# Scan and pipeline of a two-layer block on eight cores: another order of key loads, PSUM banks, evictions and the third norm

**Profiler page.** The page is one execution under the profiler, slowest core; times in us unless marked ns, Lnnn a source line. Parts: engine busy times, 40 slices in busy tenths (PEclk is TensorE's granted clock), DMA queues, the critical chain, the costliest instruction groups (busy, mean ns, idle before and its releaser), DMA issues.

```text
span 2501.4 us, 58063 instructions; the slowest of 8 cores (2474.5 to 2501.4 us)
## 1 busy us (share of the span) xinstructions
PE 2084.9 (83%) x22280; PEld 1233.9 (49%) x22280; DVE 1478.7 (59%) x1893; ACT 1442.3 (58%) x1917; POOL 315.2 (13%) x200
## 2 busy tenths in 40 slices
PE   2699946888887887867789999977899999999997
PEld 2344414555555665654566666653444444444443
DVE  2489975666766776745555555544555555555552
ACT  5567755777777777856677777752333333333331
POOL 0000002322421313211122222111000000000000
PEclk9999968788788888868999999988999999999998
DMA  7941123456555446396676666675122122122121
GB/s 173 190 139 73 71 81 82 129 150 174 139 147 157 125 141 180 108 257 217 211 238 213 211 215 215 201 251 190 34 70 58 43 68 60 43 64 55 26 51 34
DMA packets 223546, 330.26 MB, mean 132 GB/s; under 512 B 146992, under 2 KB 160688, under 8 KB 215216
## 3 DMA queue, kind: packets, MB, share of 16 engines
q1 hardware_dynamic: 202736, 212.18, 29.0%
q0 software_dynamic: 13632, 64.04, 10.4%
q10 hardware_dynamic: 6912, 50.33, 6.2%
HBM read 260.17 MB, written 84.21 MB: 138 GB/s over the span
## 4 chain that ended last, share of the span: by engine, by line
PE 52%; DVE 21%; issue 10%; DMA 8%; ACT 7%; SPq 2%; DVEq 0%; ACTq 0%; POOL 0%; POOLq 0%
PE banks L2121 9%; PE banks L2108 8%; DVE cv_sb L479 8%; PE banks L745 6%; PE banks L769 6%; PE banks L1416 6%; DMA zone_sb<-s_k 3%; PE banks L1475 2%; DMA xt_sb<-xtok 2%; PE banks L1505 2%; DMA s_q<-post_sb 1%; PE banks L1430 1%; ACT g_sb L2199 1%; PE banks L754 1%; DVE var_sb L1747 1%
## 5 line engine op out<-in xcount | busy, mean ns | idle before, releaser
L2108 PE MATMUL banks<-gw_sb,xqT_sb 128*128 128x512 fp8e4 x1024 | 243.3, 381 | 18.8 <-ACT g_sb L2199 17.7
L2108 PE MATMUL banks<-wgu_sb,xqT_sb 128*128 128x512 fp8e4 x1024 | 241.9, 379 | 0.0
L479 DVE SCALAR_TENSOR_TENSOR cv_sb<-pre_sb,convs_sb,cv_sb 128x2048 f32<-128x2048 f32 x96 | 225.7, 2351 | 22.7 <-ACT cv_sb L381 13.0
L2288 DVE SCALAR_TENSOR_TENSOR zone_sb<-banks,xs_sb,g_sb 128x512 bf16<-128x512 f32 x128 | 94.6, 748 | 190.0 <-ACT g_sb L2199 81.5
L2199 ACT ACTIVATE g_sb<-banks,xs_sb 128x512 bf16<-128x512 f32 x128 | 84.8, 686 | 181.1 <-PE banks L2108 139.3
L694 POOL TENSOR_TENSOR zone_sb<-e_sb,c_strict_sb 128x2048 f32<-128x2048 f32 x16 | 72.1, 4507 | 781.0 <-ACT e_sb L966 781.0
L2108 PEld LDWEIGHTS banks<-gw_sb,xqT_sb 128*128 128x128 bf16 x1024 | 97.9, 98 | 138.9 <-issue 29.5
L2108 PEld LDWEIGHTS banks<-wgu_sb,xqT_sb 128*128 128x128 bf16 x1024 | 100.3, 98 | 120.9 <-issue 0.3
L769 PE MATMUL banks<-gw_sb,zone_sb 128*128 128x512 bf16 x512 | 154.8, 458 | 5.3 <-DVE vb_sb L1097 5.1
L1050 DVE TENSOR_TENSOR pl_sb<-pl_sb,banks 128x512 bf16<-128x512 bf16 x128 | 84.7, 681 | 80.8 <-PE banks L745 80.2
L2121 PE MATMUL banks<-wm_sb,hT_sb 128*128 128x512 fp8e4 x512 | 118.5, 386 | 7.6 <-DMA hT_sb<-zone_sb 7.6
(11 more groups left out here) (287 smaller groups left out, 4370.8 us busy)
## 6 DMA issues: line engine op xcount, KB each, us to landing
wf_sb<-wg ACTq DMA_DIRECT2D x16, 1024.0 KB, 6.4
wf_sb<-wu ACTq DMA_DIRECT2D x16, 1024.0 KB, 6.6
wf_sb<-wd ACTq DMA_DIRECT2D x16, 1024.0 KB, 7.1
wr_sb<-wg SPq DMA_DIRECT2D x32, 512.0 KB, 4.7
wr_sb<-wu SPq DMA_DIRECT2D x32, 512.0 KB, 5.1
wr_sb<-wd SPq DMA_DIRECT2D x32, 512.0 KB, 4.9
xt_sb<-xtok SPq DMA_DIRECT2D x16, 512.0 KB, 6.8
s_v<-post_sb SPq DMA_DIRECT2D x16, 512.0 KB, 2.6
```

Source lines behind the costliest of these rows:

```text
L479: V.scalar_tensor_tensor(cv, pre[:, i:i + T], convs_t[:, jj * 4 + i:jj * 4 + i + 1], cv, OP.mult, OP.add).then_inc(*ve.done("cv", jj))
L2108: mm = T_.matmul(pb[bank], xqT_t[c % 2][:, k * 128:(k + 1) * 128], t[:, o:o + 512], start=(k == 0), stop=(k == NCH - 1))
```

**Old kernel.**

| | us |
|---|---|
| time, median of 3 runs | 2523.65 (2507.64 to 2544.08) |
| time of the profiled execution | 2502.94 |
| its span on the slowest core (others from 2474.5) | 2501.4 |
| TensorE busy | 2084.9 (83%) |
| VectorE busy | 1478.7 (59%) |
| ScalarE busy | 1442.3 (58%) |
| GpSimd busy | 315.2 (13%) |

**Computes.**

```python
q, k, v = (silu(causal_conv(x @ w.T)) for w in (q_w, k_w, v_w))   # x: rms-normed, 16 heads
beta = sigmoid(x @ b_w.T); g = -exp(A_log) * softplus(x @ a_w.T + dt_bias)
k = k - mean(k); q = q * rsqrt(sum(q * q)) / 8; k = k * rsqrt(sum(k * k))
def step(S, qt, kt, vt, bt, gt):              # S: 64 x 128 per head
    S = S * exp(gt)
    v_new = (vt - kt @ S) * bt
    S = S + outer(kt, v_new)
    return S, qt @ S
o = rmsnorm(o) * silu(x @ g_w.T)
x = layernorm(x + (o @ o_proj_w.T) @ out_proj_w.T)
x = layernorm(x + ternary_ffn(hadamard, 4-bit activations))       # its output's norm forms "x3"
x = layernorm(x + local_attention(x, window 257))
x = layernorm(x + bitlinear_ffn(x))                               # 8-bit activations, ternary weights
```

**Modification.** In the scan, the key rows' load is issued ahead of the loads of the next chunk's decay rows and gate input; TensorE starts the four exponent banks, then forms the keys' two banks, then finishes the exponents, and the ring of banks follows that order; GpSimd's masked product waits for the keys-times-beta product; VectorE instead of ScalarE empties Y; the three sum pieces of a step stand at earlier places of ScalarE's order; the state's part of the four output banks is formed before the parts that need U. In the pipeline, VectorE forms x3 ahead of the next chunk's head sums, and ScalarE copies x2f ahead of the next chunk's squares.

```diff
-                  ... "Y": "act", ...
+                  ... "Y": "dve", ...
-        f = [("kc", a, i) for i in (0, 1)] + [("E", a, i) for i in range(4)] if pre else []
+        f = [("E", a, i) for i in range(4)] + [("kc", a, i) for i in (0, 1)] if pre else []
 ps_sync:
+            if 0 <= a < NT:
+                ...
+                if a >= 2:
+                    Y.wait_ge(*pe("kc", a - 2, 1))
+                Y.dma_start(out=kr0_t[b], in_=s_k[:, :, cs]).then_inc(*ld_k0[b].done(a))
             if 0 <= d < NT:
...
                 if d >= 2:
                     Y.wait_ge(*pe("G", d - 2, 3))
                 Y.dma_start(out=xnb_t[b], in_=s_xn[:, d, :, :]).then_inc(*ld_xn[b].done(d))
-            if 0 <= a < NT:
-                ... (the same load)
 ps_pool:
                 G.wait_ge(*ac("e", a))
+                G.wait_ge(*ve("kb", a))
 ps_tensor:
-        def decays(a):
+        def decays_and_keys(a):
             for i in range(4):
                 bank_free(T_, "E", a, i)
                 T_.matmul(bank("E", a, i), idb, ramp..., start=True, stop=False)
+            T_.wait_ge(*ld_k0[a % 2](a))
+            for i in (0, 1):
+                bank_free(T_, "kc", a, i)
+                ... (the keys' 8 matmuls, which stood ahead of decays)
             for i in range(4):
                 ... (16 matmuls onto the E banks)
...
-                T_.wait_ge(*ac("out", "Y", r, 1))
+                T_.wait_ge(*ve("out", "Y", r, 1))
...
                 for i in range(4):
-                    T_.wait_ge(*ac("out", "U", r, i))
                     bank_free(T_, "O", r, i)
                     ... (4 matmuls: qg on the state)
+                for i in range(4):
+                    T_.wait_ge(*ac("out", "U", r, i))
                     ... (4 matmuls: bt on U)
 ps_act:
                 S.activation(sq_t, bankb("qt", l), AF.Square).then_inc(*ac.done("out", "qt", l))
+            if rec:
+                sums(s, 0)
             if pre:
                 silu(a, 0)
...
                 level(l, 4)
             if rec:
-                sums(s, 0)
+                sums(s, 1)
             if pre:
                 silu(a, 2)
... (O's four banks emptied)
-                sums(s, 1)
+                sums(s, 2)
...
-            if lev:
-                ... (Y's two banks emptied by AF.Copy)
-            if rec:
-                sums(s, 2)
 ps_vector:
... (X's two banks emptied)
+                for x in (0, 1):
+                    V.wait_ge(*pe("Y", l, x))
+                    V.tensor_copy(pf3[0:64, 8 * x:8 * x + 8, 64:128], bank("Y", l, x)...)
 cc_act:
                 rstd_3(c)
+            if B:
+                x2f_out(b)
             if a + 1 < NT:
                 squares(a + 1)
-            if B:
-                x2f_out(b)
 cc_vector:
-            if a + 1 < NT:
-                head_sums(a + 1)
             if C:
                 V.wait_ge(*ac("rs3", c))
                 ...
                 V.tensor_scalar(x3_t[c % 2], r3_t, ...).then_inc(*ve.done("x3", c))
+            if a + 1 < NT:
+                head_sums(a + 1)
```

More of the change, by code:

```diff
@@ L565, in program @@
                   "khT": "act", "kbT": "act", "U": "act", "KK": "dve", "O": "act", "KU": "dve", "QK": "dve",
-                  "PT": "act", "X": "dve", "N0": "act", "N21": "act", "Y": "act", "E": "act", "G": "act"}
+                  "PT": "act", "X": "dve", "N0": "act", "N21": "act", "Y": "dve", "E": "act", "G": "act"}
     LEVEL = (("L.M", "L.N"), ("L.M", "L.N", "L.P"), ("L.M", "L.N", "L.P"), ("L.M", "L.N", "L.P"),
@@ L633, in ps_sync @@
             r, l, a, d = s, s + 1, s + 2, s + 3
+            if 0 <= a < NT:
+                b = a % 2
+                cs = slice(a * CC, (a + 1) * CC)
+                if a >= 2:
+                    Y.wait_ge(*pe("kc", a - 2, 1))
+                Y.dma_start(out=kr0_t[b], in_=s_k[:, :, cs]).then_inc(*ld_k0[b].done(a))
             if 0 <= d < NT:
@@ L754, in decays @@
                 T_.matmul(bank("E", a, i), idb, ramp.unsqueeze(1).broadcast_to([128, 4, 128]), start=True, stop=False)
+            T_.wait_ge(*ld_k0[a % 2](a))
+            for i in (0, 1):
+                bank_free(T_, "kc", a, i)
+                for p in range(4):
+                    mm = T_.matmul(bank("kc", a, i)[:, hs(p, 128)], kr0_t[a % 2][:, hs(4 * i + p, 128)], cmean,
+                                   start=True, stop=True)
+                mm.then_inc(*pe.done("kc", a, i))
             for i in range(4):
@@ L776, in ps_tensor @@
             if pre:
[L777 to L784, removed]
+                decays_and_keys(a)
             if lev:
@@ L1132, in ps_vector @@
                     V.tensor_copy(x_t[0:64, x * 512:(x + 1) * 512], bank("X", l, x)[0:64, :]).then_inc(*ve.done("out", "X", l, x))
+                for x in (0, 1):
+                    V.wait_ge(*pe("Y", l, x))
+                    V.tensor_copy(pf3[0:64, 8 * x:8 * x + 8, 64:128], bank("Y", l, x)[0:64, :].rearrange("p (h t) -> p h t", h=8)
+                                  ).then_inc(*ve.done("out", "Y", l, x))
             if pre:
```

**After the run.** New time over old: 0.9659, so faster.

| | before | after |
|---|---|---|
| time, median of 4 runs, us | 2516.2 | 2427.85 |
| ratio to before, 95% interval | | 0.9659 (0.9616 to 0.9703) |
| profiled execution, time and span, us | 2502.94, 2501.4 | 2428.66, 2427.0 |

A forecast was written before the change was run, and what follows sets the result against it. TensorE was taken to set the pace in scan and pipeline, with waits every step. The scan's 48 us and the pipeline's 27 make 75 us: 2523.65 - 75 = 2449 us, range 2405 to 2495, chance 0.70 of faster by over 2%.

The forecast's parts named there:

- The scan's 48 us: Scan, turn of a step: waits for key rows and VectorE's keys mostly go, about 3 us in each of 16 steps.
- the strongest way to the other side: Scan: ScalarE's 1.90 us piece before the first gate and GpSimd's later product cost 3.4 us a step net; about 2550 us.
- the other part of it: Scan levels: GpSimd's later product holds up VectorE, 4.5 us a step if fully on the path.
- terms that were counted as nothing: Scan: VectorE freed as GpSimd's product no longer overlaps its 5.20 us product, and a shorter first gate piece; neither counted.
- The gain from moving the sum piece away from the turn: Scan turn: the absolute-sum piece of 1.90 us no longer stands ahead of ScalarE's squares of the keys; no separate size.
- The first gate piece: Scan: 3.62 us against 1.90 us for the last piece, may come down once the turn is shorter; not counted.
- The pipeline's 27 us: Pipeline: of TensorE's 35.8 us waiting for the third norm's output (x3), 27 us go, as another wait ends some steps.
- The other wait that the forecast expected to end some steps: Pipeline: an unnamed wait that ends some steps once x3 comes earlier, so 27 us are counted of 35.8.

**Why the prediction was right.**

The time forecast, 2449 us, was off by 21 us and its range held the measured 2427.85 us. The forecast took 75 us off a first median of 2523.65 us that later runs of the same kernel put lower (medians 2504.5 and 2512.3 us); the profiled spans differ by 74.4 us, and the ratio 0.9659 with its interval gives 75 to 97 us of that first median. That the time came out so near is in part luck, as the terms show.

**The main cause.** The turn of a scan step, from the last Y matmul to the next step's first gate piece, became 3.0 us shorter (median, 10.7 to 7.7 us), because TensorE no longer waits at it for key rows that were loaded late, nor for VectorE's keys before the second half of level 0. With the late load and the old bank order put back together the scan took 744.9 us instead of 713.3 on the median core, 31.6 of its 48.6 us, and the kernel 2467 us instead of 2427. The second cause is the pipeline, where x3 is formed ahead of the head sums: 587.6 to 565.5 us. That part was not undone on its own, nor was ScalarE's earlier copy of x2f told apart from it; the two stand behind a barrier of all engines, they are the only parts of the change in that stage, and in the six kernels that keep it the stage took 563 to 566 us whatever was undone in the scan.

**The scan's 48 us** were forecast as 3 us in each of 16 turns, and 48.6 us came, but not in that way. The turn gave its 3 us. Then ScalarE took 1.6 us of it back between the first and second gate piece (median, 7.1 to 8.7 us), because a sum piece of 1.9 us now stands ahead of the first gate's activation. With the pieces at their old places that stretch was 7.1 us and the scan took 701.9 us. This was named in the forecast as the strongest way to the other side, and it did happen, with 1.6 us a step of the 6.4 us (1.9 and 4.5) that it feared; the other part of it, VectorE held up by GpSimd's later product, shows in no row of TensorE's waits. So a full step fell by 2.5 us only (mean, 45.0 to 42.5), and the sum came out because of terms that were counted as nothing: two are told here, the clock below. Putting the output matmuls into two groups took 0.7 us off the stretch between the third and fourth gate piece. GpSimd's later product made the first two steps shorter: they fell by 12.7 us together, and 8.2 us of that were gone when GpSimd did not wait (the whole scan then lost 2.9 us). In those steps little else is in work, and TensorE does wait for the keys-times-beta product; the forecast looked at a full step, where VectorE's 4 us are indeed not on the path.

**The gain from moving the sum piece away from the turn** was implied and hardly shows: with the piece put back there, the median turn stayed at 7.8 us and its mean rose by 0.5 us.

**The first gate piece** "may come down" once the turn is shorter, and was not counted: it went from 3.1 to 2.9 us on average, hardly. The granted clock between 550 and 950 us was 0.83 before and 0.86 after, still a mix of the levels of 1.2 and 2.4 GHz. The shorter matmuls were elsewhere: of the scan's gain 21 us are TensorE's busy time (604.6 to 583.3 us), by an estimate some 13 of them from the output matmuls (0.8 us in each of 16 steps). The rest shows in the turn, where a matmul of the exponents took 241 ns instead of 280 and one of level 0 207 instead of 229 (some others took a little longer); with the late load and the old bank order back they took 288 and 232, and TensorE's busy time rose by 13 us again. So part of what the turn's waits had cost was a lower clock, which the forecast did not count.

**The pipeline's 27 us** came as 22 us, and again not by waits alone. The wait for x3 fell from 35.8 to 7.0 us as forecast. (The head sums that were put behind x3 take 2.6 us, just what most of the waits took; they are not longer than the longest wait of 3.7 us, as the forecast had it.) The other wait that the forecast expected to end some steps is ScalarE's serial order, which now holds up the quantized rows' transposes: 21.0 us in 13 steps, 1.6 us each. TensorE's idle time in the stage fell by 12.5 us only (83.2 to 70.7, median of the cores); the other 9.5 us are busy time, and it fell in the two groups of matmuls behind the wait for x3, where the granted clock had fallen to 1.2 GHz in many steps of the kernel before. From 1210 to 1580 us of the kernel after it stayed at 2.4 GHz, with the waits of 1.6 to 1.8 us. This gain was not in the forecast's sum.

**What to carry to other kernels.**

Two waits that stand side by side at one place cover for each other: here undoing the load's place or the banks' order alone moved the time by 2 to 9 us, both by 40 us, so test such parts in pairs before calling one idle. Follow a shortened stretch to the next wait behind it; here a piece of filler work on ScalarE took back about half of the turn's gain, and with it left where it was the scan was 11 us shorter, though the whole times do not tell the two apart. Look at TensorE's busy time beside its waits: a wait can also cost what the matmuls behind it take at the lower clock, 1.4 us in the step shown here on top of 2.65 us of waiting. Look at the ramp-up steps of a software pipeline separately, since what is hidden in a full step can be on the path there.

**What the runs showed of the hardware.**

VectorE's keys-times-beta product took 5.20 to 5.47 us in all 128 cases of the kernel before (16 on each of 8 cores), where GpSimd's product had begun 0.1 to 0.4 us earlier, and it ended 1.08 us after GpSimd's ended; alone it takes 1.22 us. That looks like standing still, not like slowing down. The Trainium skill, page "SBUF — State Buffer", section "SBUF: two separate sides", says that the port pair VectorE and GpSimd share is locked for a whole instruction, and that the loser blocks fully. The trace agrees: 1.08 us behind the end is nearly the product's whole own duration.

Matmuls on 64 rows and on 128 rows in alternating groups of four cost 0.33 us a group, in runs of sixteen 0.20 and 0.25 us. The Trainium skill, page "TensorEngine Tiling (Array Packing)", section "Key Properties", says that changing the tiling mode drains TensorE. The trace fits this, 0.8 us for the eight groups, though no run here shows the drain itself.
